# Quantizing activations two chunks to an instruction in a transformer-layer kernel on eight cores

**Profiler page.** The page is one execution under the profiler, slowest core; times in us unless marked ns, Lnnn a source line. Parts: engine busy times, 40 slices in busy tenths (PEclk is TensorE's granted clock), DMA queues, the critical chain, the costliest instruction groups (busy, mean ns, idle before and its releaser), DMA issues.

```text
span 2265.0 us, 21442 instructions; the slowest of 8 cores (2240.9 to 2265.0 us)
## 1 busy us (share of the span) xinstructions
PE 1591.0 (70%) x6724; PEld 698.7 (31%) x6724; DVE 2046.2 (90%) x2303; ACT 1072.0 (47%) x658; POOL 44.4 (2%) x52
## 2 busy tenths in 40 slices
PE   5764037888658988886588888865888888654660
PEld 3521013333223333332233333322333333222220
DVE  2258799999999999999999999999999999996988
ACT  2312345555545555555455555554555555542320
POOL 0000000000001000000010000000100000000000
PEclk9766569999878999998799999987899999876885
DMA  8301523333317853323178533331785333324103
GB/s 263 112 0 46 195 75 112 112 112 113 132 51 173 187 163 112 112 112 126 51 178 186 166 112 112 112 119 51 185 184 166 114 112 112 114 82 175 56 0 148
DMA packets 50368, 274.21 MB, mean 121 GB/s; under 512 B 5584, under 2 KB 5712, under 8 KB 24144
## 3 DMA queue, kind: packets, MB, share of 16 engines
q1 hardware_dynamic: 43344, 247.68, 30.3%
q0 software_dynamic: 6912, 25.17, 7.7%
HBM read 230.89 MB, written 41.94 MB: 120 GB/s over the span
## 4 chain that ended last, share of the span: by engine, by line
DVE 45%; issue 41%; PE 7%; DMA 2%; ACT 2%; DVEq 1%; SPq 1%; ACTq 0%
DVE Z L592 9%; DVE N L599 7%; DVE N L613 6%; DVE TR L517 5%; DVE TR L521 2%; DMA W<-wall 2%; PE PS L296 2%; DVE AB L499 1%; DVE SWW L534 1%; DVE AMW L537 1%; PE PS L324 1%; DVE AMW L530 1%; DVE RAW L503 1%; PE PS L264 1%; DVE ESW L540 1%
## 5 line engine op out<-in xcount | busy, mean ns | idle before, releaser
L324 PE MATMUL PS<-XQ,N 128*128 128x512 bf16 x4096 | 955.3, 397 | 291.0 <-DVE N L613 152.8
L324 PE MATMUL PS<-RAW,N 128*128 128x512 bf16 x2048 | 492.5, 403 | 257.9 <-DVE RAW L507 146.5
L324 PEld LDWEIGHTS PS<-XQ,N 128*128 128x128 bf16 x4096 | 411.0, 101 | 835.8 <-issue 402.8
L773 ACT ACTIVATE P<-Z,CST 128x4096 uint16<-128x4096 uint16 x96 | 356.0, 3709 | 333.4 <-DVE Z L592 333.4
L736 ACT ACTIVATE Z<-W 128x2048 bf16<-128x2048 bf16 x192 | 366.7, 1910 | 183.0 <-DMA W<-wall 149.8
L599 DVE TENSOR_TENSOR N<-W,Z 128x2048 int16<-128x2048 f32 x192 | 431.4, 2289 | 17.4 <-DVE Z L592 16.4
L324 PEld LDWEIGHTS PS<-RAW,N 128*128 128x128 bf16 x2048 | 206.1, 102 | 544.3 <-issue 339.8
L613 DVE TENSOR_TENSOR N<-N,P 128x2048 bf16<-128x2048 int16 x192 | 226.1, 1220 | 0.1
L592 DVE TENSOR_TENSOR Z<-Z,LW 128x4096 bf16<-128x4096 bf16 x96 | 220.1, 2293 | 0.4 <-DVE TW L551 0.3
L606 DVE TENSOR_TENSOR P<-P,TW 128x4096 bf16<-128x4096 bf16 x96 | 219.3, 2285 | 0.0
L718 ACT ACTIVATE AB<-RAW 128x1024 bf16<-128x1024 bf16 x75 | 79.3, 1057 | 293.4 <-DVE RAW L559 264.4
(11 more groups left out here) (135 smaller groups left out, 879.0 us busy)
## 6 DMA issues: line engine op xcount, KB each, us to landing
W<-wall SPq DMA_DIRECT2D x192, 1024.0 KB, 5.5
acc<-SCI POOLq DMA_DIRECT2D x24, 512.0 KB, 6.8
acc<-AB POOLq DMA_DIRECT2D x24, 512.0 KB, 8.7
RAW<-xT SPq DMA_DIRECT2D x16, 512.0 KB, 19.9
W<-xP SPq DMA_DIRECT2D x8, 1024.0 KB, 6.2
acc<-RAW SPq DMA_DIRECT2D x16, 512.0 KB, 2.6
XQ<-acc SPq DMA_DIRECT2D x16, 256.0 KB, 7.3
RAW<-acc SPq DMA_DIRECT2D x16, 256.0 KB, 10.6
```

The source lines that it names most:

```text
L324: mm = h.matmul(ps(bank(n) + th), nt(n)[:, c * 128:(c + 1) * 128], rhs[:, th * 512:(th + 1) * 512], start=c == 0, stop=c == HC - 1)
L773: h.activation(P[:].bitcast(U16), Z[k % 2][:].bitcast(U16), Act.Identity, bias=bits_col, scale=-1.0).then_inc(a_p, 1)
```

**Timings so far.**

- time, median of 3 (lowest, highest): 2268.09 us (2267.57, 2272.87)
- profiled execution, its own time: 2266.57 us
- its span on the slowest core: 2265.0 us
- VectorE (DVE) busy: 2046.2 us, 90%
- TensorE (PE) busy: 1591.0 us, 70%
- ScalarE (ACT) busy: 1072.0 us, 47%

**Reference program.**

```python
def _quantize_mx(x, ebits, mfrac, emax_elem, max_norm):
    xb = x.reshape(shp[:-1] + (shp[-1] // 32, 32))
    amax = jnp.max(jnp.abs(xb), axis=-1, keepdims=True)
    sexp = jnp.floor(jnp.log2(amax)) - emax_elem
    scale = jnp.exp2(sexp)
    return (_quantize_elem(xb / scale, ebits, mfrac, max_norm) * scale).reshape(shp)
_q_act = lambda x: _quantize_mx(x, 2, 3.0, 2.0, 7.5)
_q_w = lambda w: _quantize_mx(w, 2, 1.0, 2.0, 6.0)
_mx_linear = lambda x, w: jnp.einsum('bsh,oh->bso', _q_act(x), _q_w(w))

x = _layernorm(x + attention(x))                                   # x: (4, 2048, 2048)
inter = _silu(_mx_linear(x, w_gate)) * _mx_linear(x, w_up)         # 8192 wide
x = _layernorm(x + _mx_linear(inter, w_down))
```

**Modification.** The product to fp8, the widening, the clamp and the scaling each work on two neighbouring chunks in one instruction, of 2048 elements a partition. The scale and its inverse (1024 elements) are read twice through a broadcast; the bf16 result of q = 1 to 4 is two pieces of 1024 with 1024 left out between them. The four fp8 buffers become two of double size in the same space. The clamp follows its product by one pair and the scaling by two pairs (before: two and three chunks). The semaphores count pairs. Nothing else differs.

```diff
+        xq2 = lambda c: XQ[:, c * T:(c + 2) * T].rearrange("p (c t) -> p c t", c=2)
+        intq2 = lambda c: RAWB[:, c * 2 * T:(c + 2) * 2 * T].rearrange(
+            "p (c t) -> p c t", c=2)[:, :, 0:T]
...
-                        h.wait_ge(v_y, HC * (NG + 1))
+                        h.wait_ge(v_y, HC // 2 * (NG + 1))
...
-                            h.wait_ge(v_iq, HC * (0 if k == 0 else g + 1) + c + 1)
+                            h.wait_ge(v_iq, HC // 2 * (0 if k == 0 else g + 1) + c // 2 + 1)
...
-                    for c in range(HC + 3):
+                    for c in range(0, HC + 4, 2):
+                        m0 = n0 // 2 + c // 2
                         if c < HC:
                             if c >= 4:
-                                h.wait_ge(a_f8, n0 + c - 3)
-                            h.tensor_tensor(F8[c % 4], raw(c), INV, Alu.mult, saturate=False).then_inc(v_y, 1)
+                                h.wait_ge(a_f8, m0 - 1)
+                            o = AB[:].bitcast(FP8)[:, (c % 4) * T:(c % 4 + 2) * T]
+                            h.tensor_tensor(two(o), two(RAW[:, c * T:(c + 2) * T]), both(INV), Alu.mult,
+                                            saturate=False).then_inc(v_y, 1)
                         if 2 <= c < HC + 2:
                             d = dst(c - 2)
-                            h.wait_ge(a_f8, n0 + c - 1)
+                            h.wait_ge(a_f8, m0)
                             h.tensor_scalar(d, d, 7.5 / 64, -7.5 / 64, Alu.min, Alu.max).then_inc(v_cl, 1)
-                        if c >= 3:
-                            d = dst(c - 3)
-                            h.wait_ge(v_cl, n0 + c - 2)
-                            h.tensor_tensor(d, d, SC, Alu.mult).then_inc(v_iq, 1)
+                        if c >= 4:
+                            d = dst(c - 4)
+                            h.wait_ge(v_cl, m0 - 1)
+                            h.tensor_tensor(d, d, both(SC), Alu.mult).then_inc(v_iq, 1)
...
-                    for c in range(HC):
-                        h.wait_ge(v_y, HC * q + c + 1)
-                        h.activation(dst(c), F8[c % 4], Act.Copy).then_inc(a_f8, 1)
+                    for c in range(0, HC, 2):
+                        h.wait_ge(v_y, (HC * q + c) // 2 + 1)
+                        o = AB[:].bitcast(FP8)[:, (c % 4) * T:(c % 4 + 2) * T]
+                        h.activation(dst(c), o.rearrange("p (c t) -> p c t", c=2), Act.Copy
+                                     ).then_inc(a_f8, 1)
```

More of the change, by code:

```diff
@@ L90, in build_program @@
         ABH = [AB[:].bitcast(BF16)[:, j * T:(j + 1) * T] for j in range(2)]
-        F8 = [AB[:].bitcast(FP8)[:, j * T:(j + 1) * T] for j in range(4)]
         YST = [SCI[:], AB[:]]
@@ L490, in quant_chunks @@
                 def quant_chunks(q):
-                    dst = xq if q == 0 else intq
+                    dst = xq2 if q == 0 else intq2
                     n0 = HC * q
+                    both = lambda ap: ap.unsqueeze(1).broadcast_to([128, 2, T])
+                    two = lambda ap: ap.rearrange("p (c t) -> p c t", c=2)
                     h.wait_ge(v_sc, 5 * q + 5)
-                    for c in range(HC + 3):
+                    for c in range(0, HC + 4, 2):
+                        m0 = n0 // 2 + c // 2
                         if c < HC:
                             if c >= 4:
-                                h.wait_ge(a_f8, n0 + c - 3)
-                            h.tensor_tensor(F8[c % 4], raw(c), INV, Alu.mult, saturate=False).then_inc(v_y, 1)
+                                h.wait_ge(a_f8, m0 - 1)
+                            o = AB[:].bitcast(FP8)[:, (c % 4) * T:(c % 4 + 2) * T]
+                            h.tensor_tensor(two(o), two(RAW[:, c * T:(c + 2) * T]), both(INV), Alu.mult,
+                                            saturate=False).then_inc(v_y, 1)
                         if 2 <= c < HC + 2:
                             d = dst(c - 2)
-                            h.wait_ge(a_f8, n0 + c - 1)
+                            h.wait_ge(a_f8, m0)
                             h.tensor_scalar(d, d, 7.5 / 64, -7.5 / 64, Alu.min, Alu.max).then_inc(v_cl, 1)
-                        if c >= 3:
-                            d = dst(c - 3)
-                            h.wait_ge(v_cl, n0 + c - 2)
-                            h.tensor_tensor(d, d, SC, Alu.mult).then_inc(v_iq, 1)
+                        if c >= 4:
+                            d = dst(c - 4)
+                            h.wait_ge(v_cl, m0 - 1)
+                            h.tensor_tensor(d, d, both(SC), Alu.mult).then_inc(v_iq, 1)
                 def tree_step(k, s):
@@ L716, in magnitude @@
                     elif q == 1:
-                        h.wait_ge(a_f8, HC)
+                        h.wait_ge(a_f8, HC // 2)
                     h.activation(AMX[:] if i == 0 else ABH[i % 2], hi(src), Act.Abs).then_inc(a_ab, 1)
```

**Forecast.** VectorE, busy 90% of the span, was taken to bound the kernel where the change acts. 8.0 - 2 + 1 gave about 6.5 to 7 us saved, so 2261.5 us, range 2257 to 2267.

**Effect.** The kernel needs nearly the same time, 0.26% less.

The changed kernel takes 2261.47 us (median; 2259.43 to 2266.21), the kernel before 2268.09 us in the same runs: ratio 0.9974, 95% interval 0.9965 to 0.9982, so 4 to 8 us faster.

A forecast was written before the change was run, and what follows sets the result against it.

The forecast's parts named there:

- 8.0 us saved by fewer VectorE instructions: VectorE's queue in the five quantizations: 120 merged instructions drop 0.06 to 0.07 us each, saving 8.0 us.
- new wait: Each quantization's last clamp waits for its widening of 2048 elements: about 0.4 us a stage, 2 us lost.
- 1 won in the last stage: Last stage: last products end about 2.8 us earlier, releasing late loads behind VectorE's 15.4 us wait: perhaps 1 us saved.
- forecast of 3.94 us a pair: VectorE's product, clamp and scaling in the quantizations: a pair of chunks takes 3.94 instead of 4.14 us.
- TensorE gets its first chunk about 3 us later: In each stage, TensorE's start some 3 us later counts nothing, because VectorE runs ahead by three weight pairs.
- strongest way to slower: Clamp loses its fast rate on two separated output pieces: 32 pairs cost 0.54 us more each, 17 us; slower overall 0.08.

**Why the prediction was right.**

The forecast was 2261.5 us, from three terms: 8.0 us saved by fewer VectorE instructions, 2 lost to a new wait, 1 won in the last stage. The time came out at 2261.47 us against 2268.09 before, ratio 0.9974 (0.9965 to 0.9982). That the median hit to a tenth is luck: single runs of the changed kernel lie between 2259.4 and 2266.2 us. What held is the sum's first two terms (8.0 - 2 = 6.0 forecast, five stages shorter by 1.2 us measured); the third came out larger than forecast.

**Main cause: VectorE is the engine that sets the end, and each instruction that it no longer issues in the five quantizations saves about 0.07 us.** Going to two chunks an instruction cut the stage in which VectorE quantizes the activations, from its first product to the next weights' product, from 33.2 to 32.0 us on every core: 24 instructions fewer save 1.55 us, and a new wait takes 0.37 back. Going the other way, to half chunks in the unchanged kernel, raised it to 36.5 us: 3.3 us for 48 more instructions, 0.069 us each, and 2274.0 against 2254.5 us in all. With the pairing on ScalarE alone the time stayed at 2255.0 against 2254.5 us; with it on VectorE alone the stage was 32.2 us, and 6.7 of the 7.5 us that the whole change saves from the first product of the first quantization to the end were there.

**The fixed cost was read from steps, not from durations.** Durations of 1220 ns for 2048 elements and 2293 for 4096 leave 147 ns an instruction. But the next instruction starts before the last has ended: product, clamp and scaling of one chunk last 1.22 + 0.42 + 0.69 = 2.33 us and repeat every 2.07. The steps gave 0.06 to 0.07 us and a forecast of 3.94 us a pair; 3.94 was measured. The Trainium skill, "Perfetto Trace Analysis", section "Optimizing Scalar/DVE Operations", puts the access overhead of a VectorE instruction on SBUF at about 60 ns, with the profiled latency about twice that because the write acknowledgement overlaps the next instruction. The traces agree in kind: the 0.07 and 0.147 us here lie a little above both, in about the same ratio.

**The new wait had its size.** The last clamp of a stage waits 0.37 us for a widening of two chunks; forecast was 0.4. Five of these are 1.9 us.

**The term that was mis-sized is the last stage.** The forecast gave the earlier release of the late loads (32 loads of the accumulated output, which wait for the last product of the fifth quantization) "perhaps 1 us". These last products end 29.8 us after the first before and 27.0 after, 2.8 us sooner, and the chain of waits runs from there through the loads, a weight tile, ScalarE's squares and back to VectorE, which waits for these 11 to 17 us; what VectorE does in between is not on it. By that chain the whole 2.8 us should have been entered for this stage in place of its 1.2, 1.6 more and not 1. Measured from the first product of the fifth quantization to the end: 2.8 us less (267.5 to 264.7). With the loads held in the changed kernel to their old distance from the stage's end (3.3 us), 1.8 us came back and the wait for the squares rose from a mean of 13.1 to 15.5 us. That the release counts in full is argued from the chain and not shown to the tenth: these means are good to about 0.6 us, and with the pairing on ScalarE's widening alone, where the loads go out 0.9 us sooner than before, the same stretch was no shorter (267.7 us).

**The sum.** Four stages shorter by 1.2 us each (4.8) and 2.8 us in the last stretch make 7.6; measured from the first product of the first quantization to the end are 7.5 us (1951.2 to 1943.7, mean of eight cores). The difference is below the scatter of the cores. The median time fell by 6.6 us, and its interval of 4 to 8 us holds both: the time is that of the slowest core, and how late a core reaches the first product (290 to 319 us) varies by more than the change saves.

**What was set aside rightly.** TensorE gets its first chunk about 3 us later, yet VectorE's weight products wait for TensorE no more than before: 0.7 us in all on the slowest core before, no such row on the slowest after. The clamp kept its rate on two separated pieces: a median of 684 ns there, and 684 ns in the first quantization, where they adjoin. That was the strongest way to slower, and it didn't happen.

**What to carry to other kernels.**

On an engine that sets the end, merging instructions saves their number times the fixed part of the step from start to start, less the waits that larger instructions bring; take that part from the timeline, since durations overlap and more than double it here (147 ns against 65 to 70). Then ask where the chain of waits leaves the engine: in that stage count how much sooner the leaving point comes (here 2.8 us), and not how much shorter the stage is (1.2). When cores differ by more than the change is worth, measure from a common event core by core.

**Not expected.**

VectorE's steps are not quite regular. One iteration (the weights of one pair) takes 17.82 us with gate-and-up weights, but here and there one takes 18.05 to 18.2, and the profile puts it down to "issue" or mostly to an earlier instruction of VectorE itself. Of the 95 iterations 6 are longer by 0.3 to 0.4 us before, 5 after, and about 20 by 0.2 to 0.4 us in the kernel before with VectorE's instructions cut in halves. They fall at the same iterations on all eight cores of a kernel: between the third and fourth in-place quantizations four of the changed kernel's five lie together and one of before's, so that group shows a gain of only 0.1 us where its neighbours show 1.5. In the half-chunk kernel about 14 more such pauses of about 0.3 us make 4 us, which is near the 5 us that its time behind the first product grew beyond its stages. One group of VectorE shows them in the list by line, before and then with half chunks (idle time last):

```profile
L551 DVE TENSOR_SCALAR TW<-ESW 128x256 uint16<-128x256 uint16 x96 | 21.4, 222 | 0.2 <-issue 0.2
```
```profile
L557 DVE TENSOR_SCALAR TW<-ESW 128x256 uint16<-128x256 uint16 x96 | 21.4, 223 | 1.4 <-issue 1.4
```

That they grow in number with the instructions fits a cost of fetching these, and the traces support it. The page's queue 14 moves instructions (58 packets before, on its slowest core). With half chunks 16 pauses a core can be placed between the first product and the last stage, 128 in all; an 8 KB packet of this queue starts 0.5 to 1.1 us behind the pause in 93 of them and within 5 us in all, where chance would put one into the shorter window in about 2 of 128. No experiment moved these packets, so that they cause the pauses is not shown.
